# Shift terms moved to GpSimd behind batch 0, idle transposes and gates reordered, and layer 2 of two more units as three products, in a fused graph-attention and expert kernel

## The chip, the cores and the metric

The kernel runs on the 8 cores of one Trainium2 chip, all with the same program and different rows of the graph. The metric is the time of the slowest core, in device microseconds (us); lower is better. The median of three runs before the change is 98.4 us.

## The reference

For 8 batches of 1024 nodes with 128 features:

```
n  = layernorm(x)
h  = n @ W.T
e  = leaky_relu(h @ a_left [:, None] + h @ a_right [None, :], 0.2)
e  = where(adj == 0, -1e9, e)
x1 = x + softmax(e) @ h
z  = layernorm(x1)
w  = softmax(mean over the 8 batches of z @ Wr + br)            # one weight per node and expert
h1 = relu(bn1(z @ W1[e] + b1));  h2 = relu(bn2(h1 @ W2[e] + b2))  # 8 experts
out = x1 + sum over e of w[e] * (h2 @ Wo[e] + bo[e])
```

Each core computes 128 of the 1024 rows for all 8 batches: attention from its 128 rows to all 1024 nodes, then the 8 experts on its 8 x 128 tokens.

## The kernel before

**Head.** One transfer (`front`) brings the small parameters and the first half of batch 0's x; SP then issues the second half, and x and adjacency of the batches in turn. VectorE (DVE) centres W (`Wc`, L797); TensorE (PE) makes from it the two score vectors (L1075 to L1077), ScalarE (ACT) copies them out (`wr_b` L544, `Wc_views`). GpSimd (POOL) takes the inverse roots for both batch norms by a `pow`: L408 for layer 2 (`bn_s[:, E:]`, then L410, which releases `s2_ready`), and L411 for layer 1 (`bn_s[:, 0:E]`), ahead of the first `rstd(0)`. DVE makes the additive terms of layer 2 in `second_shifts` (L654 to L664), four instructions on 8 columns each, between the two halves of batch 0's statistics. PE fills idle time with `keep_warm(n)` (L919), n matmuls of the identity with itself, 2 records each.

**Attention loop.** For each batch b: DVE takes the statistics of all nodes (`batch_stats`, L630, four instructions) and the dot products with the score vectors (`node_sums`, L636, eight, and `own_sum`); POOL makes variance, inverse root (`rstd`, L352 and L362), `r_kept` (L370), `l_col` (L377) and the scaled x (`scaled`, L384); PE spreads the scores over the rows (`row_scores`, L899 and L903); ACT turns the adjacency into a mask (L462) and takes the sloped part (`rising`, L472); DVE takes score and maximum (L671); ACT the exponential (L481); PE transposes and multiplies (L928, L941, L949). Each engine's order is written out by hand; semaphores join them. SP reloads an adjacency slot when the mask that read it is done.

**Hand-over.** After batch 7's attention: `copy_attT`, `project`, `residual` (L681), statistics, POOL's `rstd2(3)` (L391), normalise, token transposes, router logits, the softmax over experts, and eight transposes (L1119) that spread the route over the partitions (`route_b`). PE starts units in between. ACT rounds W2 in `second_weights_hi` and POOL takes the rests in `second_weights_lo`, in two halves.

**Experts.** A unit k is expert k % 8 with token half k // 8; there are 16. A product of precision float32 is made either as one fp32 matmul or as three products of rounded parts (hi x hi, lo x hi, hi x lo). Layer 1 (L991 to L993) is three products for all units; layer 2 (L1008 as one, L1013 to L1016 as three) is three for the units in `SPLIT2`, 4 to 14; layer 3 for those in `SPLIT`, 2 to 13. A tick of PE is layer 1 of one unit, layer 3 of earlier ones, and layer 2 of the unit before. ACT applies layer 1's relu (L512), the early units' layer-2 relu (L519) and the roundings (L454: `round_a1`, `round_gated` in the order `cast_in`); DVE the gate (L731: relu and route weight) and the remainders (`remainder1` L754, `remainder2` L762). The last unit goes in quarters (L1037 to L1049, L771, L780), and two stores of the second half end the kernel; the first half (`output(0)`, L786) is stored from tick 9 on.

Of the kernel before, what the change touches and what calls it, by code (L numbers as in the profile page):

```python
# [8 lines left out]
P = 128  # L9
# [23 lines left out]
def gat_moe(nc, front, x_pairs, adj, weights, out):  # L33
# [14 lines left out]
    with ctx:  # L48
# [201 lines left out]
        def half(h):  # L250
            return slice(h * HALF, (h + 1) * HALF)
# [26 lines left out]
        SPLIT = range(2, LAST - 1)  # L278
        SPLIT2 = list(range(4, LAST))
        W2_PARTS = [half(1), half(0)]  # L280

        def cast_in(tick):

            return {7: [2, 3], 8: [4, 5], 9: [6, 7], 10: [8]}.get(tick, [tick - 2] if tick > 10 else [])

        def w2_part(e):
            return 1 if e >= E // 2 else 2

# [52 lines left out]
        def _(pool):  # L341
# [37 lines left out]
            def scaled(b):  # L379
                pool.wait_ge(n_rstd_ready, b + 1)  # L380

                if b >= XS_SLOTS:
# [3 lines left out]
                   ALU.mult).then_inc(xs_ready, 1)  # L386

            def rstd2(q):
                pool.wait_ge(x1_var_ready, q + 1)
                two = slice(2 * q, 2 * q + 2)  # L390
                tt(x1_rstd[:, two], x1_var[:, two], minus_half[:, 0:2], ALU.pow).then_inc(x1_rstd_ready, 1)  # L391
# [17 lines left out]
            pool.wait_ge(bn_step, 2)  # L409
            tt(bn_s[:, E:], bn_s[:, E:], pair[1][:, E:], ALU.mult).then_inc(s2_ready, 1)  # L410
            tt(bn_s[:, 0:E], bn_t[:, 0:E], minus_half[:, 0:E], ALU.pow).then_inc(bn_step, 1)  # L411
            for b in range(2):
                rstd(b)
                node_scores(b)
                own_score(b)
            scaled(0)
            for b in range(2, B + 1):
                if b < B:
                    rstd(b)
                    node_scores(b)  # L420
                    own_score(b)
                scaled(b - 1)
                if b in (4, 6):
                    rstd2((b - 4) // 2)
# [15 lines left out]
            weights_lo(1)  # L440
            second_weights_lo(0)
            rstd2(3)
            pool.wait_ge(shift_T_psum_read, 1)
# [4 lines left out]
            pool.wait_ge(gate_ready, 4)  # L448
            second_weights_lo(1)

        @block.scalar
        def _(act):
# [122 lines left out]
            tokens_hi(2)  # L575
            relu1(1)
            second_weights_hi()
            copy_attT(B - 1)
            relu1(2)
            relu2(0)  # L580
# [39 lines left out]
        def _(dve):  # L620
# [27 lines left out]
            def own_sum(b):  # L648
# [3 lines left out]
                dot(b, 0, wl_b, xw_one[:], l_raw[:, b:b + 1]).then_inc(lw_ready, 1)  # L652

            def second_shifts():  # L654

                dve.wait_ge(bn_step, 2)
                v.tensor_tensor(bn_t[:, E:], pair[2][:, E:], pair[3][:, E:], ALU.subtract).then_inc(t2_step, 1)
                dve.wait_ge(t2_step, 1)
                dve.wait_ge(s2_ready, 1)
                v.tensor_tensor(bn_t[:, E:], bn_t[:, E:], bn_s[:, E:], ALU.mult).then_inc(t2_step, 1)  # L660
                dve.wait_ge(t2_step, 2)
                v.tensor_tensor(bn_t[:, E:], bn_t[:, E:], pair[4][:, E:], ALU.add).then_inc(t2_step, 1)
                dve.wait_ge(t2_step, 3)
                v.tensor_scalar(neg_t2[:], bn_t[:, E:], -1.0, None, ALU.mult).then_inc(t2_step, 1)  # L664

# [73 lines left out]
            def last_weights_hi():  # L739
                dve.wait_ge(w_loaded[2], 16)  # L740
                v.tensor_copy(wo_hi[:], w_raw[:, 2]).then_inc(wo_hi_ready, 1)

            def round_a1(k):
                j = SPLIT2.index(k)
                dve.wait_ge(a1_ready, k + 1)
                v.tensor_copy(a1_hi[:, j % 2], a1[:, k % A1_SLOTS]).then_inc(a1_hi_ready, 1)

# [49 lines left out]
            v.tensor_scalar(Wc[:], W_sb, W_mean[:, 0:1], None, ALU.subtract).then_inc(W_step, 1)  # L797
            second_shifts()
            batch_stats(0, range(TP // 2, TP))
# [43 lines left out]
            tokens_lo(2)  # L843
            last_weights_hi()
            residual(B - 1)
            x1_statistics(3)
            x1_variance(3)
            normalise(3)
            tokens_lo(3)

# [13 lines left out]
            dve.wait_ge(t2_step, 4)  # L864
            for k in range(LAST):
                gate(k)
                if k == 3:
                    remainder1(6)
                if 3 <= k <= 7:
                    remainder2(k - 1)  # L870
                if k in (4, 6):
                    remainder1(7 if k == 4 else 8)
                if k == 7:
                    remainder2(7)
                if k in (7, 8):
                    remainder1(k + 2)
                if k == 9:
                    output(0, y_ready)
                if 10 <= k < LAST - 1:
                    remainder1(k + 1)  # L880
                if 8 <= k < LAST - 1:
                    remainder2(k)
            output(1, y_before_last)
            last_gate()
            last_output()

        @block.tensor
        def _(pe):
# [183 lines left out]
            pe.wait_ge(ident_ready, 1)  # L1072
            keep_warm(5)
            pe.wait_ge(W_step, 3)
# [3 lines left out]
            second_scales()  # L1078
            keep_warm(3)

# [98 lines left out]
```

## Time and profile before

| | before |
|---|---|
| median of three runs | 98.4 us (98.37 to 98.7) |
| the profiled execution's own time | 98.57 us |
| its span, slowest core (core 3) | 96.8 us |
| spans of the eight cores | 94.8 to 96.8 us |
| busy: PE, DVE, ACT, POOL | 88.3, 77.3, 74.2, 53.7 us |
| granted TensorE clock, mean | 1.00 |
| DMA: mean of the span | 111 GB/s, nearly all before 36 us |

The span runs from the first to the last instruction of the slowest core; the execution's own time is 1.8 us longer. The page shows three stages: up to 15 us a head with idle engines, to about 50 us the attention loop with DVE and ACT near 10 tenths busy, and to 94 us the experts with PE at 9 tenths or more in each slice. Matmuls are pipelined, so a busy PE can hide short waits; those show with its weight loads (PEld).

### The profile page before, as it was taken

To read this page: it belongs to the slowest core of one execution; us is meant where nothing else is said; L and a number is where in the kernel's file an instruction comes from. 1 tells how busy PE (TensorE), PEld (TensorE's weight loads), DVE (VectorE), ACT (ScalarE), POOL (GpSimd) and SP (SyncE) were. 2 spreads that over 40 slices of the span, in tenths; PEclk is the share of its full clock that TensorE was granted. 3 is DMA by queue.
4 is the path that set the end of the run, shared out by engine and by line. 5 is a ranking of instruction groups with operands and counts; after the bars stand their busy time and mean duration, and the time that the engine had idled before them with its cause. 6 is when DMAs were issued, how large, how long until landed. Compare 5 with 4: busy or idle time off the path is not lost.

```text
span 96.8 us, 1846 instructions; the slowest of 8 cores (94.8 to 96.8 us)
## 1 busy us (share of the span) xinstructions
PE 88.3 (91%) x524; PEld 73.3 (76%) x524; DVE 77.3 (80%) x293; ACT 74.2 (77%) x132; POOL 53.7 (56%) x72
## 2 busy tenths in 40 slices
PE   3669699798999999999999999999999999999980
PEld 3559588697989898999788876778577688578760
DVE  0159948999999999999596715489599999999970
ACT  5016448999998999999988986899988784998500
POOL 4099795798889888989998895900600000000000
PEclk9999999999999999999999999999999999999999
DMA  1999999989979991000000000000000000200003
GB/s 24 268 312 330 296 332 300 256 247 290 312 279 234 283 372 58 7 0 0 0 0 7 0 0 0 0 0 0 0 0 0 7 0 3 112 0 0 0 0 108
DMA packets 3322, 10.73 MB, mean 111 GB/s; under 512 B 368, under 2 KB 624, under 8 KB 3312
## 3 DMA queue, kind: packets, MB, share of 16 engines
q1 hardware_dynamic: 3312, 10.62, 36.0%
q8 instruction: 4, 0.07, 0.3%
q14 instruction: 6, 0.05, 0.2%
HBM read 10.09 MB, written 0.52 MB: 110 GB/s over the span
## 4 chain that ended last, share of the span: by engine, by line
PE 39%; DVE 30%; ACT 10%; issue 9%; POOL 6%; DMA 4%; DVEq 0%; ACTq 0%
DVE y_out L636 8%; DVE score L671 7%; DVE n_stats L630 7%; PE bank L941 4%; DMA front_sb<-front 4%; ACT slope_part L472 4%; PE bank L1008 4%; PE bank L991 3%; PE bank L993 3%; PE bank L992 3%; PE bank L1030 2%; PE bank L1013 2%; PE bank L1016 2%; PE bank L899 2%; PE bank L1027 2%
## 5 line engine op out<-in xcount | busy, mean ns | idle before, releaser
L941 PE MATMUL bank<-probsT,xs 128*128 128x128 f32 x128 | 16.1, 279 | 1.3 <-ACT probsT L454 1.3
L941 PEld LDWEIGHTS bank<-probsT,xs 128*128 128x128 f32 x128 | 15.0, 192 | 2.2 <-issue 1.7
L384 POOL TENSOR_TENSOR xs<-front_sb,n_rstd 128x1024 f32<-128x1024 f32 x8 | 15.7, 1964 | 0.2 <-issue 0.2
L636 DVE CUSTOM_DVE_ANT_0 y_out<-front_sb,wr_b 128x128 f32<-128x128 f32 x64 | 14.6, 284 | 0.0
L362 POOL TENSOR_TENSOR n_rstd<-n_var,minus_half 128x8 f32<-128x8 f32 x8 | 14.1, 1764 | 0.7
L512 ACT ACTIVATE a<-bank,bn_t,bn_s 128x512 f32<-128x512 f32 x16 | 12.3, 771 | 1.9 <-PE bank L993 1.8
L472 ACT ACTIVATE slope_part<-bank,l_col 128x512 f32<-128x512 f32 x16 | 10.1, 690 | 2.8 <-PE bank L903 2.7
L630 DVE BATCH_NORM_STATS2 n_stats<-front_sb 128x6 f32<-128x256 f32 x32 | 11.7, 411 | 0.0
L899 PE MATMUL bank<-ident,r_kept 128*128 128x128 f32 x64 | 10.4, 292 | 0.8 <-POOL r_kept L370 0.8
L671 DVE CUSTOM_DVE_ANT_0 score<-bank,slope_part 128x1024 f32<-128x1024 f32 x8 | 9.7, 1216 | 1.5 <-ACT slope_part L472 1.5
L481 ACT ACTIVATE probs<-score,neg_max 128x1024 f32<-128x1024 f32 x8 | 9.2, 1152 | 1.3 <-DVE neg_max L671 1.3
L899 PEld LDWEIGHTS bank<-ident,r_kept 128*128 128x128 f32 x64 | 8.2, 148 | 1.9 <-POOL r_kept L370 1.1
L462 ACT ACTIVATE mask<-adj_t,big 128x1024 bf16<-128x1024 int32 (+1 forms) x9 | 9.4, 1061 | 0.0
L762 DVE TENSOR_TENSOR a_lo<-a_g,a_hi 128x512 fp32r<-128x512 f32 x12 | 8.3, 689 | 1.4 <-ACT a_hi L454 1.0
L454 ACT ACTIVATE a_hi<-a_g 128x512 fp32r<-128x512 f32 x12 | 7.4, 627 | 2.4 <-DVE a_g L731 2.0
L454 ACT ACTIVATE probsT<-bank 128x512 f32<-128x512 f32 x16 | 8.7, 603 | 0.0
L928 PE MATMUL bank<-ident,probs 128*128 128x128 f32 x64 | 8.3, 273 | 0.0
L919 PE MATMUL bank<-ident 128*128 128x128 f32 x30 | 6.5, 396 | 1.6 <-POOL ident L347 1.6
L919 PEld LDWEIGHTS bank<-ident 128*128 128x128 f32 x30 | 6.3, 308 | 2.0 <-POOL ident L347 1.6
L754 DVE TENSOR_TENSOR a_lo<-a,a_hi 128x512 fp32r<-128x512 f32 x11 | 7.6, 689 | 0.2 <-ACT a_hi L454 0.2
L991 PE MATMUL bank<-xT_hi,w_hi 128*128 128x512 f32 x16 | 7.7, 482 | 0.0
L928 PEld LDWEIGHTS bank<-ident,probs 128*128 128x128 f32 x64 | 7.3, 141 | 0.1
(137 smaller groups left out, 201.1 us busy)
## 6 DMA issues: line engine op xcount, KB each, us to landing
adj_t<-adj SPq DMA_DIRECT2D x8, 512.0 KB, 7.0
front_sb<-x_pairs SPq DMA_DIRECT2D x7, 512.0 KB, 8.0
w_raw<-weights SPq DMA_DIRECT2D x3, 512.0 KB, 6.8
front_sb<-front SPq DMA_DIRECT2D x1, 384.0 KB, 3.8
front_sb<-x_pairs SPq DMA_DIRECT2D x1, 256.0 KB, 4.7
out_T<-y_out SPq DMA_DIRECT2D x1, 256.0 KB, 2.0
out_T<-y_out SPq DMA_DIRECT2D x2, 128.0 KB, 1.8
```

The costliest lines, as they stand in the source:

```text
L362: tt(n_rstd[:, b % 3], n_var[:, b % 2], minus_half[:, 0:T], ALU.pow).then_inc(n_rstd_ready, 1)
L384: tt(xs[:, b % XS_SLOTS].rearrange("p (t e) d -> p t e d", e=2), pair_view(x_t[:, b % X_SLOTS]), n_rstd[:, b % 3].rearrange("p (t e) -> p ...
L454: return nc.scalar.activation(dst, src, ACT.Copy)
L472: nc.scalar.activation(slope_part[:, b % 2, half(h)], rb[:, half(h)], ACT.Relu, bias=l_col[:, b % 2:b % 2 + 1], scale=1.0 / KEEP).then_inc ...
L512: nc.scalar.activation(a1[:, k % A1_SLOTS], bank[:, k % 2], ACT.Relu, bias=bn_t[:, e:e + 1], scale=bn_s[:, e:e + 1]).then_inc(a1_ready, 1)
L630: last = v.bn_stats(n_stats[:, b % 2, t], x_t[:, b % X_SLOTS, t * 2 * D:(t + 1) * 2 * D])
L636: return v.tensor_tensor_reduce(products, pair_view(x_t[:, b % X_SLOTS])[:, t // 2, t % 2], weights, 1.0, 0.0, ALU.mult, ALU.add, out)
L671: v.tensor_tensor_reduce(score[:, b % 2], rb, slope_part[:, b % 2], -(1.0 - SLOPE), 3e38, ALU.add, ALU.min, neg_max[:, b % 2:b % 2 + 1]).t ...
L899: mm(rb[:, t * P:(t + 1) * P], r_kept[:, b % 2, t:t + 1].to_broadcast([P, P]), ident[:], start=(t % 4 == 0), stop=False, is_transpose=True)
L919: mm(bank[:, 5, 0:P], ident[:], ident[:], start=True, stop=True)
L928: last = nc.tensor.transpose(bank[:, 2 + h, t * P:(t + 1) * P], probs[:, b % 2, q * P:(q + 1) * P], ident[:])
L941: last = mm(attT_ps, xs[:, b % XS_SLOTS, t], probsT[:, b % 2, t * P:(t + 1) * P], start=(t == 0), stop=(t == T - 1))
```

## The change

1. POOL: `bn_s[:, 0:E]`'s `pow` (L411) stands behind batch 0's `rstd`, `node_scores` and `own_score`. DVE's `second_shifts` is taken from the head and runs on POOL behind `scaled(2)`.
2. PE: `keep_warm` ahead of the first product grows from 5 to 8; the one behind `second_scales` shrinks from 3 to 1.
3. Layer 2 of units 2 and 3 is three products. Their roundings and remainders run on DVE, ahead of `residual(7)` and behind `normalise(3)`. W2 is rounded in three parts: experts 4 to 7, then 2 and 3, then 0 and 1 (the last part's rest behind gate 3, as before).
4. ACT: `relu1(2)` stands ahead of `second_weights_hi` and `copy_attT(7)`; `round_gated(6)` moves from tick 9 to 8.
5. DVE: gates 4, 6 move ahead of the remainders that stood before them; `output(0)` moves from tick 9 to behind the last full gate, and `output(1)` behind `last_gate`.

```
-        SPLIT2 = list(range(4, LAST))
-        W2_PARTS = [half(1), half(0)]
+        SPLIT2 = list(range(2, LAST))
+        W2_PARTS = [half(1), slice(2 * P, 4 * P), slice(0, 2 * P)]
-            return {7: [2, 3], 8: [4, 5], 9: [6, 7], 10: [8]}.get(tick, [tick - 2] if tick > 10 else [])
+            return {7: [2, 3], 8: [4, 5, 6], 9: [7], 10: [8]}.get(tick, [tick - 2] if tick > 10 else [])
-            return 1 if e >= E // 2 else 2
+            return 1 if e >= E // 2 else 2 if e >= 2 else 3
# POOL: second_shifts as on DVE before, with nc.gpsimd, then
+            rstd(0)
+            node_scores(0)
+            own_score(0)
             tt(bn_s[:, 0:E], bn_t[:, 0:E], minus_half[:, 0:E], ALU.pow).then_inc(bn_step, 1)
-            for b in range(2):
-                rstd(b)
-                node_scores(b)
-                own_score(b)
+            rstd(1)
+            node_scores(1)
+            own_score(1)
             scaled(0)
...
                 scaled(b - 1)
+                if b == 3:
+                    second_shifts()
...
             second_weights_lo(0)
+            second_weights_lo(1)
             rstd2(3)
...
             pool.wait_ge(gate_ready, 4)
-            second_weights_lo(1)
+            second_weights_lo(2)
# ACT
             relu1(1)
+            relu1(2)
             second_weights_hi()
             copy_attT(B - 1)
-            relu1(2)
# DVE
             v.tensor_scalar(Wc[:], W_sb, W_mean[:, 0:1], None, ALU.subtract).then_inc(W_step, 1)
-            second_shifts()
             batch_stats(0, range(TP // 2, TP))
...
             last_weights_hi()
+            round_a1(2)
+            remainder1(2)
             residual(B - 1)
             x1_statistics(3)
             x1_variance(3)
             normalise(3)
+            round_a1(3)
+            remainder1(3)
             tokens_lo(3)
...
+            for k in range(4):
                 gate(k)
+            remainder1(6)
+            gate(4)
+            remainder2(2)
+            remainder2(3)
+            remainder1(7)
+            gate(5)
+            gate(6)
+            remainder2(4)
+            remainder2(5)
+            remainder1(8)
+            gate(7)
+            remainder2(6)
+            remainder1(9)
+            remainder2(7)
+            for k in range(8, LAST - 1):
+                gate(k)
+                if k == 8:
+                    remainder1(10)
+                if k >= 10:
+                    remainder1(k + 1)
+                remainder2(k)
+            gate(LAST - 1)
+            output(0, y_ready)
+            last_gate()
             output(1, y_before_last)
-            last_gate()
             last_output()
# PE
-            keep_warm(5)
+            keep_warm(8)
...
             second_scales()
-            keep_warm(3)
+            keep_warm(1)
```

## Rows read from the trace of the kernel before

**Rows 1.** Spans of two cores, us, with their mean granted clock.

```profile
core 2: 95.1 us, clock 1.000
core 3: 96.8 us, clock 1.000
```

**Rows 2.** Timeline of core 3's head: start, us, engine, line, operation [idle before it].

```profile
5.76 0.79 PE L1075 MATMUL bank<-Wc,front_sb 128*128 128x128 f32 x2 [1.66 <-DVE Wc L797]
...
6.59 0.28 ACT L544 ACTIVATE wr_b<-bank 128x128 f32<-128x128 f32 x1 [4.58 <-PE bank L1075]
6.74 1.64 POOL L411 TENSOR_TENSOR bn_s<-bn_t,minus_half 128x8 f32<-128x8 f32 x1
7.37 0.75 DVE L630 BATCH_NORM_STATS2 n_stats<-front_sb 128x6 f32<-128x256 f32 x2
8.04 0.27 DVE L636 CUSTOM_DVE_ANT_0 y_out<-front_sb,wr_b 128x128 f32<-128x128 f32 x1
8.88 1.78 POOL L362 TENSOR_TENSOR n_rstd<-n_var,minus_half 128x8 f32<-128x8 f32 x1
...
10.99 1.97 PE L899 MATMUL bank<-ident,r_kept 128*128 128x128 f32 x8 [0.76 <-POOL r_kept L370]
...
14.79 1.23 DVE L671 CUSTOM_DVE_ANT_0 score<-bank,slope_part 128x1024 f32<-128x1024 f32 x1 [1.53 <-ACT slope_part L472]
```

**Rows 3.** Timeline of core 2's head, same columns.

```profile
10.16 1.34 ACT L462 ACTIVATE mask<-adj_t,big 128x512 bf16<-128x512 int32 x2 [1.16 <-DMA adj_t<-adj]
10.41 1.09 PE L899 MATMUL bank<-ident,r_kept 128*128 128x128 f32 x8 [1.27 <-POOL r_kept L370]
11.81 1.27 ACT L472 ACTIVATE slope_part<-bank,l_col 128x512 f32<-128x512 f32 x2 [0.31 <-PE bank L903]
13.11 1.23 DVE L671 CUSTOM_DVE_ANT_0 score<-bank,slope_part 128x1024 f32<-128x1024 f32 x1 [0.43 <-ACT slope_part L472]
```

**Rows 4.** Timeline of POOL on core 3: one round of the loop, two chained small operations.

```profile
24.09 0.20 POOL L370 TENSOR_TENSOR r_kept<-r_raw,n_rstd 128x8 f32<-128x8 f32 x1 [0.18 <-POOL n_rstd L362]
26.57 0.20 POOL L352 TENSOR_SCALAR n_var<-n_stats 128x8 f32<-128x8 f32 x1 [0.27 <-DVE n_stats L630]
28.80 0.20 POOL L370 TENSOR_TENSOR r_kept<-r_raw,n_rstd 128x8 f32<-128x8 f32 x1 [0.18 <-POOL n_rstd L362]
50.50 0.20 POOL L430 TENSOR_TENSOR bn_t<-bn_t,bn_s 128x8 f32<-128x8 f32 x1
50.78 0.20 POOL L432 TENSOR_TENSOR bn_t<-bn_t,front_sb 128x8 f32<-128x8 f32 x1
```

**Rows 5.** Timeline of core 3 between attention and experts.

```profile
56.62 0.28 ACT L454 ACTIVATE attT<-bank 128x128 f32<-128x128 f32 x1 [0.39 <-PE bank L941]
57.77 0.35 DVE L681 SCALAR_TENSOR_TENSOR x<-bank,row_rcp,front_sb 128x128 f32<-128x128 f32 x1 [2.19 <-PE bank L949]
63.66 0.85 PEld L1119 LDWEIGHTS bank<-ident,route 128*128 128x128 f32 x8 [0.31 <-DVE route L860]
```

**Rows 6.** The chain that ended last: start, us, what (one matmul form each).

```profile
59.56 0.86 PE bank L1008 x2
...
64.75 0.23 PE bank L1013
```

**Rows 7.** Waits between 64 and 92 us, core 3: total, times, longest.

```profile
PEld bank L1030 <- DVE a_lo L762: 1.1, 3, 0.5
...
DVE a_lo L762 <- ACT a_hi L454: 1.0, 1, 1.0
PEld bank L1013 <- DVE a_g L731: 0.5, 1, 0.5
PEld bank L1016 <- DVE a_lo L754: 0.4, 1, 0.4
```

**Rows 8.** Timeline of core 3's tail.

```profile
91.55 0.69 DVE L786 TENSOR_TENSOR y_out<-bank,yc_T 128x512 f32<-128x512 f32 x1
93.71 0.79 DVE L780 TENSOR_TENSOR y_out<-bank,y_out 128x256 f32<-128x256 f32 x2 [0.68 <-PE bank L1049]
```

More of the change, by code:

```diff
@@ L386, in scaled, with second_shifts @@
                    ALU.mult).then_inc(xs_ready, 1)
+            def second_shifts():
+                tt(bn_t[:, E:], pair[2][:, E:], pair[3][:, E:], ALU.subtract).then_inc(t2_step, 1)
+                pool.wait_ge(t2_step, 1)
+                pool.wait_ge(s2_ready, 1)
+                tt(bn_t[:, E:], bn_t[:, E:], bn_s[:, E:], ALU.mult).then_inc(t2_step, 1)
+                pool.wait_ge(t2_step, 2)
+                tt(bn_t[:, E:], bn_t[:, E:], pair[4][:, E:], ALU.add).then_inc(t2_step, 1)
+                pool.wait_ge(t2_step, 3)
+                nc.gpsimd.tensor_scalar(neg_t2[:], bn_t[:, E:], -1.0, 1.0, ALU.mult, ALU.mult).then_inc(t2_step, 1)
             def rstd2(q):
@@ L652, in own_sum @@
                 dot(b, 0, wl_b, xw_one[:], l_raw[:, b:b + 1]).then_inc(lw_ready, 1)
[L654 to L664, printed above, removed]
             def scores(b):
@@ L745, in round_a1 @@
                 dve.wait_ge(a1_ready, k + 1)
+                if j >= 2:
+                    dve.wait_ge(z2_ready, SPLIT2[j - 2] + 1)
                 v.tensor_copy(a1_hi[:, j % 2], a1[:, k % A1_SLOTS]).then_inc(a1_hi_ready, 1)
@@ L864, in _ @@
             dve.wait_ge(t2_step, 4)
-            for k in range(LAST):
+            for k in range(4):
                 gate(k)
[L867 to L879, printed above, removed]
+            remainder1(6)
[17 more added lines that the diff above has]
+                if k >= 10:
                     remainder1(k + 1)
-                if 8 <= k < LAST - 1:
-                    remainder2(k)
+                remainder2(k)
+            gate(LAST - 1)
+            output(0, y_ready)
+            last_gate()
             output(1, y_before_last)
-            last_gate()
             last_output()
```

## The prediction, on record before the changed kernel ran

> **What bounds the kernel now.** I read four views in this order.
>
> First the spans of the cores: they differ by 2 us although all run the same program, and core 2 ends 1.7 us ahead of core 3 [rows 1]. Then the timelines of the heads say why. The first score (L671) starts at 14.79 us on core 3 and at 13.11 on core 2 [rows 2, 3]. From there to the end it is 96.8 - 14.79 = 82.0 us on core 3 and 95.1 - 13.11 = 82.0 on core 2: whatever the head is late, the whole kernel is late, and the time is set by the core with the latest first score. On core 3 the eight transposes of L899 take 1.97 us, on core 2 1.09: TensorE was at the lower of its two levels on core 3 (1.2 GHz) and at the higher (2.4 GHz) on core 2. From the start of L899 to the score it is 14.79 - 10.99 = 3.80 us at the lower level and 13.11 - 10.41 = 2.70 at the higher [rows 2, 3].
>
> Third, the head's chain on core 3 [rows 2]: POOL's `pow` L411 ends at 8.38, only then comes batch 0's inverse root (8.88 to 10.66), and 0.33 us later PE starts at 10.99. DVE goes on with the statistics only at 7.37, behind `second_shifts` and its waits for POOL, so that the dot products start late too (8.04), and it stands idle 1.53 us ahead of the score. Nothing on DVE waits between 8.04 and 13.26 (14.79 less the idle 1.53): 5.22 us of work.
>
> Fourth, the waits of the expert stage: PE's weight loads there wait 1.1 + 0.5 + 0.4 = 2.0 us for DVE's remainders and a gate, while DVE itself waits once 1.0 us for a rounding of ACT [rows 7].
>
> **The head.** L411 leaves the chain ahead of batch 0, and `second_shifts` leaves DVE. The statistics' second half then waits for `Wc` (5.7, since it released PE at 5.76) and for its transfer, which lies somewhere between that and 7.37; up to 6.1 it costs nothing, as its 0.75 us then end before 6.87, and I take that end. `wr_b` ends at 6.87, so the dot products start at 6.95, 1.09 earlier. POOL is free of L410 at about 6.8; variance and root take what they took, L352 about 0.3 and L362 1.78, so `r_kept` is at about 9.0 and PE starts L899 at 9.25, 1.75 us earlier [rows 2].
>
> Three chains then race to the first score. (a) DVE's own work: 6.95 + 5.22 = 12.2. (b) PE and ACT from L899: 9.25 + 2.70 = 11.95 at the higher level, 9.25 + 3.80 = 13.05 at the lower. (c) The mask: on core 2 it starts when the adjacency lands, at 10.16, takes 1.34, then the sloped part needs 1.27 with PE already done, and 0.08 to the score: 12.85 [rows 3]. On core 3 the mask isn't late. So the slowest core has its first score at about 12.85 in place of 14.79: **-1.9 us**. Two other bounds: 12.2 if no core's adjacency is late (-2.6), and 13.1 if one is still at the lower level there (-1.7).
>
> The level itself: before, PE stands 1.66 us idle ahead of L1075 [rows 2], behind `keep_warm(5)`. The three more are 6 records, at the lower level 1.97 / 8 = 0.25 us each: 1.5 of the 1.66 us are filled, and PE is then busy without a gap to the end of `row_scores(0)`. Core 2 reached the higher level after less than that [rows 3]. I take the higher level for all cores. Beside the rows, the Trainium skill, TensorE: Matmul & The Clock Gate (Part 4: PE-mode transpose), says that transpose-mode matmuls don't count as PE activity for the gate. By that rule the 16 transposes of `second_scales` and `row_scores` bring nothing and two of three real matmuls between them are gone, which would leave all cores low; core 2's higher level directly behind the eight transposes of `second_scales` speaks neither way, as real matmuls went before. It is the second rival below.
>
> **Does the loop keep the gain?** L411's 1.64 us now lies between batch 0 and batch 1 on POOL: `own_score(0)` ends near 9.4, L411 at 11.0, then `rstd(1)`, so `r_kept(1)` comes at 13.3 where row_scores(1) may first use it at 12.2 + 1.2 = 13.4 (after the score). Behind it are `l_col(1)` and `scaled(0)`, and for those waits ACT and PE, with room of 0.1 us on core 3 and more on others. A round from `r_kept` to `r_kept` is 28.80 - 24.09 = 4.71 us, of which POOL waits 0.27 for DVE's statistics: its own work is 4.44, and it has 0.3 us of room in each round. `second_shifts` on POOL is four operations at the pitch of 50.78 - 50.50 = 0.28 [rows 4], 1.1 us, behind `scaled(2)`. Queued behind it: `rstd(4)`, `r_kept(4)`, `l_col(4)`, for which PE and then ACT wait. Adding the rounds up from 13.3 and from 12.2, `r_kept(4)` comes at 13.3 + 3 x 4.44 + 1.1 = 27.7 and is first of use at the end of score 3, at 12.2 + 3 x 4.71 + 1.2 = 27.5, or later, as the rounds with a pair's statistics are longer. So the cover is thin but holds: 0 us; without it 1.1 us at worst. SP's queue gains from earlier masks: the adjacency slots are reissued earlier. The data of batches 2 to 7 lay ready before. 0 us.
>
> **Hand-over, 55 to 64 us (times of core 3 before).** Layer 2 of units 2 and 3 costs PE 3 x 0.23 = 0.70 in place of 0.86 each [rows 6]: -0.3 on PE. But the chain over `residual(7)` ends this stage, since the route transposes L1119 were released by DVE [rows 5]. ACT now does `relu1(2)` ahead of `copy_attT(7)`, which stood idle 0.39 before it; by my count the copy starts at 57.0 and not 56.62. PE's fp32 layer 2 of unit 0 (0.86) runs meanwhile, so that I estimate 0.1 of it as exposed in `residual(7)`. Unit 2's rounding and remainder on DVE fall in the 2.19 us in which it waited ahead of `residual(7)` [rows 5]. POOL's `rstd2(3)` waits for one more part of W2: another 0.1 by estimate. Unit 3's work on DVE lies where it waits for ACT's copy of the tokens. So the route comes 0.2 us later and PE's saving is spent waiting for it: **+0.2 us** (bounds: -0.3, all of PE's saving; +0.5, with `copy_attT` fully exposed).
>
> **Experts.** From L1119 on I set the instructions of both engines out at the pitches of the trace: 0.23 a product of PE [rows 6], and for DVE what a gate or a remainder takes, 0.6 to 0.7. The 1.0 us in which DVE waited for ACT's rounding of gate 2 [rows 7] now holds gate 4. DVE is 0.6 us ahead from there: remainders 3 and 5 come 0.5 to 0.6 earlier, against waits of at most 0.5, so two of the three waits of L1030 vanish. `round_gated(6)` in tick 8 costs ACT nothing on the path (layer 1's relu of unit 9 +0.1). Then `output(0)` (0.69) no longer stands between gates 9 and 10. The wait of 0.5 ahead of layer 2 of unit 11 hangs on gate 9 through ACT's rounding and relu; I leave 0.2 of it. After that nine products a tick (2.08 us) leave DVE 0.1 to 0.2 of room, as before. Sum: **-0.9 us** (bounds: 0, if PE waits as long for other remainders; -2.0, all waits gone).
>
> **Tail.** `output(0)` now lies between gate 14 and `last_gate`, as `output(1)` did (91.55, 0.69) [rows 8]; the same cover. `output(1)` moves behind `last_gate` into the time that DVE waited for the last product (0.68), and 0.69 just overfills it: **+0.1 us**. The first half's store now runs some 2 us ahead of the last two and is done by then.
>
> **Sum.** -1.9 + 0.2 - 0.9 + 0.1 = -2.5 us against the profiled execution's 98.57: 96.1. That execution lies 0.17 above the median 98.4, so the median after is **95.9 us**.
>
> **Rivals.**
> 1. *The forecast*: head, small loss, expert gain as above. 95.9. Chance 0.6.
> 2. *The lower level stays through `row_scores(0)`*: score at 13.05, and `keep_warm(7)`, 14 records at 0.25 less overlap, 3.0 us, then ends at 14.9, 0.7 us behind the first score's end (14.2), so batch 1 is late too: 0.7 worse than the forecast. 96.6. For it: core 3 of before. Against: the longer busy stretch. Chance 0.12.
> 3. *The experts give nothing back*: DVE was near full there and only its order changes; ACT's roundings or new waits take the place of the old. 95.9 + 0.9 = 96.8. Chance 0.15.
> 4. *POOL becomes the bound of the loop*: `second_shifts` and L411 are late by their whole 1.1 us. 97.0. Chance 0.07.
> 5. *Slower*: PE falls to the lower level in the loop, since it now waits for the mask (10.2 to 10.9 us) behind a shorter `keep_warm`. Eight records cost 1.97 - 1.09 = 0.88 us more at the lower level [rows 2, 3]; a batch has at least 32 (8 row transposes, 8 of the probabilities, 16 of the product with the nodes): +3.5 a batch. One whole batch decides it: 95.9 + 3.5 = 99.4. Against: core 2's L899 stood 1.27 us idle and ran at the higher level. Chance 0.03.
> The rest, 0.03, is a larger gain, to 95.
>
> **Range.** 95.0 (no late adjacency, -0.6, and a little more of the waits) to 97.1 (rival 4). A measurement of this kernel can tell about 0.5% from no change, 0.5 us. Faster by more: 0.94; within: 0.02; slower: 0.04.
>
> **What would show it.** L411 behind `l_col`; L899 at about 9.2 us on the slowest core with 1.1 us for eight; first scores of all cores between 12 and 12.9 and the spans within 1 us of each other; 82.0 - 0.6 = 81.4 us or less from the first score to the end. In the waits: L1030's total under 0.5. L1119 0.2 us later after the first score than before (48.9 us). Wrong would be: a wait of the mask or of DVE for a transfer above 0.5 us behind batch 1, POOL without idle time from 25 to 35 us and ACT waiting for it, or an expert stage as long as before, 63.66 to 91.3.

## The result and the profile after

The changed kernel is slower: 99.31 us (median of 4 runs, 99.18 to 99.48) against 98.39 us for the kernel before on the same chip (98.13 to 98.7), a ratio of 1.0084 with a 95% interval of 1.0051 to 1.0118. The prediction was 95.9 us, between 95.0 and 97.1. The profiled execution took 99.48 us against 98.57 before, so it shows the difference: 0.91 us. Its slowest core is now core 6; core 3's row answers to [rows 1]. In some executions the cores of one die run at a lower granted clock and take longer: the ratios leave such executions out, and of run `b`, where nearly all were so, only cores 4 to 7 are read.

```profile
core 2: 97.2 us, clock 1.000
core 3: 97.2 us, clock 1.000
...
core 6: 97.7 us, clock 1.000
```

The spans now lie within 0.8 us (96.9 to 97.7; before 2 us). To find where the time went I cut the execution of the slowest core at four instructions of VectorE that both kernels have (the first and the last score, `residual(7)` and the route); each number is a difference of two starts in the timelines.

| stretch, us | before, core 3 | after, core 6 | change |
|---|---|---|---|
| start to first score | 14.79 | 13.54 | -1.25 |
| first score to last (eighth) score | 34.32 | 34.41 | +0.09 |
| last score to `residual(7)` | 8.66 | 9.89 | +1.23 |
| `residual(7)` to the route | 5.60 | 7.04 | +1.44 |
| route to the end (experts, tail) | 33.43 | 32.82 | -0.61 |

The hand-over, on which the prediction put +0.2 us, costs 2.67. Timeline of core 6 after, the rows that answer to [rows 5] (start us, us, engine, line, operation [idle before <- releaser]):

```profile
54.70 1.27 POOL L410 TENSOR_TENSOR w_lo<-w_raw,w_hi 128x512 fp32r<-128x512 f32 x1
54.73 1.51 DVE L752 CAST a_hi<-a 128x512 fp32r<-128x512 f32 x1 [0.31 <-ACT a L528]
55.92 2.59 POOL L406 TENSOR_TENSOR w_lo<-w_raw,w_hi 128x512 fp32r<-128x512 f32 x2
56.28 1.64 DVE L760 TENSOR_TENSOR a_lo<-a,a_hi 128x512 fp32r<-128x512 f32 x1
57.84 0.34 DVE L685 SCALAR_TENSOR_TENSOR x<-bank,row_rcp,front_sb 128x128 f32<-128x128 f32 x1
...
60.24 0.42 DVE L752 CAST a_hi<-a 128x512 fp32r<-128x512 f32 x1
60.47 2.43 POOL L463 TENSOR_TENSOR wo_lo<-w_raw,wo_hi 128x1024 fp32r<-128x1024 f32 x1 [0.61 <-DVE xn L709]
60.69 2.75 DVE L760 TENSOR_TENSOR a_lo<-a,a_hi 128x512 fp32r<-128x512 f32 x1
63.37 0.41 DVE L715 TENSOR_TENSOR xT_lo<-bank,xT_hi 128x256 fp32r<-128x256 f32 x1
...
65.02 0.42 DVE L752 CAST a_hi<-a 128x512 fp32r<-128x512 f32 x1
...
65.47 0.69 DVE L760 TENSOR_TENSOR a_lo<-a,a_hi 128x512 fp32r<-128x512 f32 x1
```

The last two rows are the same two operations for unit 4, alone: 0.42 and 0.69 us. For unit 2 they take 1.51 and 1.64, for unit 3 the remainder takes 2.75. No row shows a wait: the time stands as duration. Each long one lies beside a subtraction of GpSimd and ends 0.3 to 0.6 us behind it: the remainder of unit 3 at 60.69 + 2.75 = 63.44, GpSimd's `wo_lo` at 60.47 + 2.43 = 62.90. The lengthening is (1.51 - 0.42) + (1.64 - 0.69) + (2.75 - 0.69) = 4.10 us, of which VectorE's idle time there hid a part. The page shows it as a mean: 920 ns for a remainder, and 689 in the kernel before.

```profile
L760 DVE TENSOR_TENSOR a_lo<-a,a_hi 128x512 fp32r<-128x512 f32 x13 | 12.0, 920 | 0.6 <-ACT a_hi L470 0.4
```

The head did what was forecast, with one input worse. Core 6, answering to [rows 2, 3]:

```profile
8.91 0.20 POOL L370 TENSOR_TENSOR r_kept<-r_raw,n_rstd 128x8 f32<-128x8 f32 x1
...
9.17 1.09 PE L915 MATMUL bank<-ident,r_kept 128*128 128x128 f32 x8 [1.16 <-POOL r_kept L370]
9.21 1.64 POOL L425 TENSOR_TENSOR bn_s<-bn_t,minus_half 128x8 f32<-128x8 f32 x1
10.90 1.33 ACT L478 ACTIVATE mask<-adj_t,big 128x512 bf16<-128x512 int32 x2 [2.43 <-DMA adj_t<-adj]
...
12.24 1.27 ACT L488 ACTIVATE slope_part<-bank,l_col 128x512 f32<-128x512 f32 x2
...
13.54 1.23 DVE L675 CUSTOM_DVE_ANT_0 score<-bank,slope_part 128x1024 f32<-128x1024 f32 x1 [1.71 <-ACT slope_part L488]
```

The root (now L425) lies behind `l_col`, the eight transposes start at 9.17 and take 1.09 us. Then everything waits for the adjacency, which landed at 10.90 on this core (10.16 in [rows 3], from which chain (c) was reckoned).

Core 4 differs. TensorE stood idle for 1.92 us ahead of the same eight transposes, and they took 1.66 us:

```profile
9.76 1.66 PE L915 MATMUL bank<-ident,r_kept 128*128 128x128 f32 x8 [1.92 <-POOL r_kept L370]
```

The granted clock there was 0.57 from 10 to 11 us and 0.50 from 11 to 13, the lower of the two levels, and it was back at 1.00 by 14 us. With its adjacency at 10.12 this core has its first score at 13.24, about 0.4 us later than the same sum gives at the higher level (10.12 + 2.69 = 12.81, an estimate).

On the leading cores the work goes on with a surprise; VectorE's first dot product of batch 2 on core 3:

```profile
13.71 1.90 POOL L384 TENSOR_TENSOR xs<-front_sb,n_rstd 128x1024 f32<-128x1024 f32 x1
...
14.92 0.83 DVE L652 CUSTOM_DVE_ANT_0 y_out<-front_sb,wr_b 128x128 f32<-128x128 f32 x1
```

It takes 0.83 us where the others take 0.28, beside GpSimd's scaling `xs`, and ends behind it. In the kernel before the longest of core 3's 64 dot products takes 0.325 us. From first to second score it is 4.93 us on this core, 4.39 or 4.40 on cores 4, 6 and 7.

The waits of core 6 from 64 to 98 us (total, times, longest), answering to [rows 7]:

```profile
PEld bank L1135 <- DVE route L869: 0.9, 1, 0.9
...
PEld bank L1046 <- DVE a_lo L768: 0.4, 2, 0.2
...
PEld bank L1032 <- DVE a_lo L760: 0.4, 1, 0.4
```

Layer 3's weight loads wait 0.4 us in place of 1.1. And the tail, answering to [rows 8]:

```profile
93.79 0.68 DVE L792 TENSOR_TENSOR y_out<-bank,yc_T 128x512 f32<-128x512 f32 x1
...
94.64 0.79 DVE L786 TENSOR_TENSOR y_out<-bank,y_out 128x256 f32<-128x256 f32 x2 [0.16 <-PE bank L1065]
```

### The profile page after: what moved, and what is told of

The parts are those of the page before. It is cut to its first block, busy times and chain, and to the rows that moved or that the text cites. A ratio compares the mean times of both kernels' runs of the same rounds, so it can differ in the third digit from the quotient of the medians.

```text
span 97.7 us, 1860 instructions; the slowest of 8 cores (96.9 to 97.7 us)
## 1 busy us (share of the span) xinstructions
PE 85.9 (88%) x524; PEld 71.3 (73%) x528; DVE 83.0 (85%) x293; ACT 74.0 (76%) x133; POOL 55.3 (57%) x77
## 4 chain that ended last, share of the span: by engine, by line
DVE 35%; PE 35%; ACT 10%; DMA 9%; issue 6%; SPq 1%; POOL 1%; DVEq 0%; ACTq 0%
DMA adj_t<-adj 9%; DVE y_out L652 8%; DVE score L675 7%; DVE n_stats L646 7%; DVE a_lo L760 3%; PE bank L1007 3%; PE bank L1046 3%; PE bank L1044 3%; PE bank L1043 3%; PE bank L1029 3%; PE bank L1032 3%; PE bank L1008 3%; PE bank L1009 3%; ACT slope_part L488 3%; PE bank L1030 3%
## 5 line engine op out<-in xcount | busy, mean ns | idle before, releaser
L760 DVE TENSOR_TENSOR a_lo<-a,a_hi 128x512 fp32r<-128x512 f32 x13 | 12.0, 920 | 0.6 <-ACT a_hi L470 0.4
L915 PE MATMUL bank<-ident,r_kept 128*128 128x128 f32 x64 | 9.6, 275 | 2.0 <-POOL r_kept L370 1.2
L488 ACT ACTIVATE slope_part<-bank,l_col 128x512 f32<-128x512 f32 x16 | 10.1, 689 | 0.1
L915 PEld LDWEIGHTS bank<-ident,r_kept 128*128 128x128 f32 x64 | 7.3, 137 | 2.9 <-POOL r_kept L370 1.3
L406 POOL TENSOR_TENSOR w_lo<-w_raw,w_hi 128x256 fp32r<-128x256 f32 (+1 forms) x3 | 3.7, 1250 | 7.1 <-DVE a_g L735 7.1
L935 PE MATMUL bank<-ident 128*128 128x128 f32 x32 | 5.9, 353 | 1.6 <-POOL ident L347 1.6
```

The costliest lines, as they stand in the source:

```text
L488: nc.scalar.activation(slope_part[:, b % 2, half(h)], rb[:, half(h)], ACT.Relu, bias=l_col[:, b % 2:b % 2 + 1], scale=1.0 / KEEP).then_inc ...
L760: v.tensor_tensor(a1_lo[:, j % 2], a1[:, k % A1_SLOTS], a1_hi[:, j % 2].bitcast(F32), ALU.subtract).then_inc(a1_lo_ready, 1)
L915: mm(rb[:, t * P:(t + 1) * P], r_kept[:, b % 2, t:t + 1].to_broadcast([P, P]), ident[:], start=(t % 4 == 0), stop=False, is_transpose=True)
```

## The experiments

The theory, called P in the expectations: a VectorE instruction that reads two tensors from SBUF (and the casts and tensor-scalar operations between SBUF buffers) and a GpSimd instruction that reads SBUF don't run at once; one stands until the other is through. Its rivals differ by run: the added instructions' own length, TensorE's clock, the order of the work. Each kernel shares its runs of the kernel before with those of its chip. Where a run has a median and a ratio, the ratio decides.

**Which part costs.** Four kernels: the changed one without the products of units 2 and 3, and the kernel before with one part of the change each.

```diff
 a_units23_single (from the changed kernel)
-        SPLIT2 = list(range(2, LAST))
+        SPLIT2 = list(range(4, LAST))     # W2 in two parts again
-            round_a1(2); remainder1(2)      # and those of unit 3
 c_before_plus_23: the kernel before with these lines, W2 in three parts and
   relu1(2) ahead of the roundings, as in the changed one
 f_before_plus_head: with root, second_shifts, keep_warm(8), keep_warm(1)
 g_before_plus_order: with cast_in and the gates' order, outputs too
```

> The changed kernel with part 3 undone alone: layer 2 of units 2 and 3 is one fp32 product again, W2 is rounded in two halves, and DVE no longer rounds and subtracts for these units; head, gate order and relu1(2) stay as changed. Theory P (the long DVE instructions of part 3, 1.5 to 2.8 us in place of 0.4 to 0.7, block each other with POOL's subtractions, and the router chain waits for them): from residual(7) to the route about 5.6 us as before the change in place of 7.0, residual(7) itself 1.2 us earlier after the last score; the kernel about 2.5 us faster than changed, 96.8 us. Rival Q (the delay comes from relu1(2) and the roundings of ACT ahead of copy_attT(7)): no more than 0.5 us of it comes back, 98.8. Rival R (the expert order costs it): nothing comes back, 99.3.

Measured: 97.33 us, ratio 0.9918 (0.9882 to 0.9954). The loss is gone, though the gain is 0.5 us short of what was expected. `relu1(2)` still stands ahead of `copy_attT(7)` here, so it isn't what cost the time.

> The kernel before with part 3 alone (units 2 and 3 as three products, W2 in three parts, relu1(2) ahead of the roundings). Theory P: route 2.7 us later after the last score than before, expert stage as before: 98.4 + 2.7 = 101.1 us. Rival Q: the same size, but without any DVE instruction of L754's form above 1 us. By the prediction on record: 98.6.

Measured: 101.05 us, ratio 1.0295 (1.0252 to 1.0339). The two stretches of the hand-over are 9.90 and 7.04 us, as in the changed kernel; in `a` they are 8.66 and 5.60.

> The kernel before with the head alone (root behind batch 0, second_shifts on POOL, keep_warm 8 and 1). Theory S (first scores at 12 to 13.5 us, then the first dot product of batch 2 blocked by POOL's scaled(0) on the cores that are ahead, so that the second score gains only 1.2 us on the slowest core): 98.4 - 1.2 = 97.2 us, first dot of batch 2 0.8 to 1.0 us. By the prediction on record: 98.4 - 1.9 = 96.5.

Measured: 97.43 us, ratio 0.9915 (0.9884 to 0.9946), near the expected.

> The kernel before with the order alone (gates ahead of remainders, round_gated(6) a tick earlier, output(0) behind the last full gate). If the parts add up: from the route to the end 0.65 us less than before, 97.75 us. By the prediction on record 0.8 less, 97.6. Rival: the gain hangs on the late start of the stage in the changed kernel, and alone it gives nothing, 98.4.

Measured: 98.5 us, ratio 1.0006 (0.997 to 1.0042): missed. The order alone gives nothing; the route-to-end stretch stays at 33.3 to 33.6 us. So the loss is all in part 3 of the change (units 2 and 3, with W2 in three parts), the gain all in the head, and the shorter expert stage of the changed kernel (32.8 to 33.0 us) needs another explanation. The timeline of `g` (core 2) has it:

```profile
68.45 0.68 DVE L754 TENSOR_TENSOR a_lo<-a,a_hi 128x512 fp32r<-128x512 f32 x1
68.61 1.68 POOL L395 TENSOR_TENSOR w_lo<-w_raw,w_hi 128x512 fp32r<-128x512 f32 x1 [5.74 <-DVE a_g L731]
...
69.05 1.78 DVE L731 SCALAR_TENSOR_TENSOR a_g<-front_sb,neg_t,route_b 128x512 f32<-128x512 f32 x1
```

Gate 4, moved into VectorE's 1.0 us of idle time, takes 1.78 us in place of 0.74: the idle time was where GpSimd's rest of W2 ran. The filling pays what it fills.

**The mechanism by itself.** `m` adds two instructions to the kernel before, whose results nothing uses, at the place where unit 3's work stands in the changed kernel:

```diff
             normalise(3)
+            x1f = x1[:].rearrange("p q d e -> p (q d e)")
+            v.bn_stats(W_stats[:], x1f[:, 0:256]).then_inc(probe, 1)
+            v.tensor_tensor(y_out[:, 512:768], x1f[:, 0:256], x1f[:, 512:768], ALU.subtract).then_inc(probe, 1)
             tokens_lo(3)
```

> The kernel before with two extra DVE instructions whose results go nowhere, put where DVE waits behind normalise(3) and POOL runs wo_lo: first the statistics of 256 columns (one input in SBUF), then a subtraction of 256 columns with both inputs in SBUF. Theory P: the statistics take their usual 0.42 us, the subtraction (0.35 to 0.42 us by size) lasts until wo_lo ends, 1.5 us or more, and tokens_lo(3), one input in PSUM and one in SBUF, is usual at 0.42 when its turn comes. Rival (any DVE instruction is slowed beside POOL): the statistics are long too. Rival (neither): all short.

Core 3:

```profile
59.64 0.42 DVE L851 BATCH_NORM_STATS2 W_stats<-x 128x6 f32<-128x256 f32 x1
59.87 2.36 POOL L448 TENSOR_TENSOR wo_lo<-w_raw,wo_hi 128x1024 fp32r<-128x1024 f32 x1 [0.61 <-DVE xn L706]
59.98 2.53 DVE L852 TENSOR_TENSOR y_out<-x 128x256 f32<-128x256 f32 x1
...
62.44 0.41 DVE L712 TENSOR_TENSOR xT_lo<-bank,xT_hi 128x256 fp32r<-128x256 f32 x1
```

The statistics (one input), begun beforehand, take their usual 0.42 us. The subtraction of 256 columns with two SBUF inputs takes 2.53, longer than one of 512 columns alone (0.69), and stands until GpSimd is through. `residual(7)` to route grows from 5.60 to 6.72 us; the single execution took 99.24 us.

`b` makes GpSimd's `wo_lo` wait until unit 3's remainder is done:

```diff
             pool.wait_ge(wo_hi_ready, 1)
+            pool.wait_ge(a1_lo_ready, 2)
```

> The changed kernel, in which POOL starts wo_lo (L463, 2.4 us) only when DVE's remainder of unit 3 is done; all of DVE's work stays. Theory P (the two block each other): that remainder takes 0.7 us in place of 2.75, tokens_lo(3) and the route come about 1.7 us earlier, and the kernel is 1.5 us faster than changed, 97.8 us. Rival (the remainder is long by itself, or from PE's or ACT's reads): it stays at 2.75 us, and the time at 99.3 or above.

Core 5:

```profile
60.24 0.69 DVE L761 TENSOR_TENSOR a_lo<-a,a_hi 128x512 fp32r<-128x512 f32 x1
61.07 2.39 POOL L464 TENSOR_TENSOR wo_lo<-w_raw,wo_hi 128x1024 fp32r<-128x1024 f32 x1 [1.66 <-DVE a_lo L761]
61.09 0.42 DVE L716 TENSOR_TENSOR xT_lo<-bank,xT_hi 128x256 fp32r<-128x256 f32 x1 [0.15 <-ACT xT_hi L471]
...
61.88 1.60 DVE L866 TENSOR_SCALAR logit_off<-logits,logit_max 128x8 f32<-128x8 f32 x1
```

The remainder is back at 0.69 us, the mechanism was right, but the expected 97.8 us wasn't (the fastest execution took 99.07): the stretch only falls from 7.04 to 6.65 us, because an operation on 8 columns (0.24 us in the kernel before) now takes 1.60, and the exponential of the route waits for it. `xT_lo`, of whose two inputs one is a bank of PSUM, takes 0.42 beside the same `wo_lo`.

These rows agree with the Trainium skill, SBUF — State Buffer (Who interferes with whom): VectorE and GpSimd have a pair of ports in common that one instruction holds to its end; a VectorE instruction with two SBUF inputs contends with a GpSimd instruction that reads SBUF, and one with at most one SBUF input, outside of the fast modes of copies and tensor-scalar operations, doesn't. `m` and `b` show both halves.

**The head.** `h` is `a` with the old warm-up lengths; `i` is `a` with the root one step later.

```diff
 h_a_keep_warm_5_3
-            keep_warm(8)      /  keep_warm(1)
+            keep_warm(5)      /  keep_warm(3)
 i_a_root_behind_scaled
             own_score(0)
-            tt(bn_s[:, 0:E], bn_t[:, 0:E], minus_half[:, 0:E], ALU.pow)
...
             scaled(0)
+            tt(bn_s[:, 0:E], bn_t[:, 0:E], minus_half[:, 0:E], ALU.pow)
```

> Part 3 undone as before in this series, and keep_warm back at 5 and 3 in place of 8 and 1. If the clock mattered to the head: L915's eight transposes of batch 0 take 1.97 us on some cores in place of 1.1 to 1.2, the slowest first score comes 0.5 to 1 us later and the kernel is 0.5 us slower than its twin with 8 and 1. If the transfer of the adjacency or DVE's own work bounds the first score: within 0.3 us of the twin.

Measured: 97.31 us, ratio 0.9907 (0.9875 to 0.9938): in time the same as `a`. In the rows it is not the same. The eight transposes of batch 0 take 1.09 us on all eight cores of `a`; with the shorter warm-up they take 1.50 to 1.81 us on five cores and 1.27 on a sixth. Core 0, then core 1:

```profile
10.16 1.74 PE L910 MATMUL bank<-ident,r_kept 128*128 128x128 f32 x8
...
11.14 1.33 ACT L477 ACTIVATE mask<-adj_t,big 128x512 bf16<-128x512 int32 x2 [2.02 <-DMA adj_t<-adj]
```

Core 0 had its adjacency at 9.73 and scored only at 13.52. But core 1, with 1.09 us for its transposes, waited for its adjacency until 11.14 and scored at 13.78, later than core 0. So the longer warm-up does raise TensorE's level, as forecast, and the late transfer hides it from the time. What it would be worth with an early adjacency on all cores wasn't measured.

> Part 3 undone, and the layer-1 root (L425, 1.64 us) moved on, behind scaled(0). Theory S: scaled(0) then ends 1.6 us earlier, ahead of batch 2's dot products; the first dot takes 0.27 us in place of 0.8 to 1.0, and the second score comes 0.5 us earlier on the cores that were blocked; the kernel 0.3 to 0.5 us faster than its twin, unless rstd(2), 0.7 us later, takes it back (r_kept(2) released PE 0.3 us ahead of need before), then within 0.2 us.

Measured: 97.81 us, ratio 0.9942 (0.9918 to 0.9966): no better than `a`. First to second score is 4.37 us on all cores now, but `xs` comes later afterwards and meets the dots of batch 3 (core 7):

```profile
18.99 1.91 POOL L384 TENSOR_TENSOR xs<-front_sb,n_rstd 128x1024 f32<-128x1024 f32 x1
19.28 1.77 DVE L651 CUSTOM_DVE_ANT_0 y_out<-front_sb,wr_b 128x128 f32<-128x128 f32 x1
```

Second to last score grows by 1.2 to 1.5 us on most cores.

**GpSimd's part of W2 in the experts.** All four start from `a`. `p` moves the rest of W2 behind gate 4, `r` halves it (three parts, two early, as in the changed kernel), `s` puts the halved rest beside a gate that reads a bank, `t` does so with both halves.

```diff
 p: -            pool.wait_ge(gate_ready, 4)
    +            pool.wait_ge(gate_ready, 5)
 r: -        W2_PARTS = [half(1), half(0)]
    +        W2_PARTS = [half(1), slice(2 * P, 4 * P), slice(0, 2 * P)]
    +            second_weights_lo(1)        # ahead of rstd2(3)
 s: r, and wait_ge(gate_ready, 6) ahead of the last part
 t: r's parts; part 1 behind wait_ge(gate_ready, 6), part 2 behind wait_ge(a1_lo_ready, 5)
```

> The changed kernel without the three products for units 2 and 3 and with W2 in two parts (as a_units23_single), and POOL's rest of W2 waits for gate 5 instead of gate 4, so that it starts beside gate 6, which reads a bank of PSUM and not SBUF. In a_units23_single that rest (1.67 us) lay beside gate 4's follower, which took 1.78 us instead of 0.74. Theory P (VectorE instructions with two SBUF inputs and GpSimd instructions that read SBUF exclude each other): that gate is back at 0.74, gate 6 keeps 0.74 although it lies beside the W2 rest, the remainder behind it pays what is left, 0.5 to 0.6 us; the stage from the route to the end 33.5 becomes 33.0 to 33.2, the time 97.33 becomes 96.9 to 97.1, ratio about 0.985. Rival (PE's waits come from the order of the instructions, the sharing costs the stage nothing): no change, 97.3. Second rival (the later W2 part holds up PE in layer 2): 97.5 or more, with a wait of PE for w_lo.

Measured: 98.08 us, ratio 0.9965 (0.9935 to 0.9994). I had miscounted the gates: the count 5 is reached by gate 4, not by gate 5, so the rest ran beside remainders 2 and 3 (core 0):

```profile
67.09 0.74 DVE L734 SCALAR_TENSOR_TENSOR a_g<-front_sb,neg_t,route_b 128x512 f32<-128x512 f32 x1
...
67.91 1.29 POOL L406 TENSOR_TENSOR w_lo<-w_raw,w_hi 128x512 fp32r<-128x512 f32 x1 [7.00 <-DVE a_g L734]
68.21 2.14 DVE L767 TENSOR_TENSOR a_lo<-a_g,a_hi 128x512 fp32r<-128x512 f32 x2 [0.38 <-ACT a_hi L469]
```

Gate 4 is back at 0.74, the pair of remainders takes 2.14 in place of 1.28. PE's wait for them is 1.4 us in total (0.9 on the same core of `a`, 1.1 on its slowest): the exclusion only chose a worse victim.

> The changed kernel without the three products for units 2 and 3, but with W2's low part still in three parts, two of them early. The last part is then half as long (1.1 us instead of 1.67). Theory P: the gate beside it loses 0.5 us less, PE's waits in the expert stage fall from 1.1 to about 0.4 us in total, and the stage from the route to the end is 32.9 to 33.1 us, as in the changed kernel, instead of 33.5; the hand-over pays up to 0.4 us if the second early part makes the offset root of the last x1 late. Time 96.8 to 97.2. Rival (the changed kernel's faster expert stage comes from the three products of units 2 and 3 or from its reordered gates): the stage stays at 33.5, time 97.3 to 97.6.

Measured: 96.92 us, ratio 0.9858 (0.9818 to 0.9898): with `s` below, from which it can't be told apart, the fastest kernel of this study that computes the whole result. Gate 4 takes 1.23 us and PE's wait at the remainders is 0.4 us; route to end is 32.9 us on core 0 against 33.5 in `a`. The hand-over is 8.69 + 5.67 us, 0.1 more than before the change, so the extra early part of W2 isn't what cost 2.67. The order alone gives nothing (`g`), and neither do the three parts under the old order: in `c`, which has them together with the products of units 2 and 3, the stretch from the route to the end is 33.4 to 33.6 us on all cores, with PE's waits at the remainders at 1.1 us as before. The changed kernel's gain in the experts needs both, the shorter rest of W2 and the new order.

> As r_a_w2_three_parts, but the last part of W2 (256 columns) waits until gate 5 is done (two gates later), so that it starts beside gate 6, whose tensor input is a bank of PSUM. Theory P: both run at once, gate 4 is back at 0.74 us (1.23 in r), gate 6 stays at 0.74, the part itself takes 0.65, no remainder is longer. The stage from the route to the end 32.9 becomes 32.6 to 32.9; 96.7 to 96.9 us, ratio 0.982 to 0.986. If the rule were that any two operations of the two engines exclude each other, gate 6 would take 1.2 to 1.4 us and the time would be as in r, 96.9 or above.

```profile
70.81 0.74 DVE L735 SCALAR_TENSOR_TENSOR a_g<-bank,neg_t,route_b 128x512 f32<-128x512 f32 x1
70.97 0.74 POOL L406 TENSOR_TENSOR w_lo<-w_raw,w_hi 128x256 fp32r<-128x256 f32 x1 [9.93 <-DVE a_g L735]
```

Core 2: the two run together, and gate 4 takes 0.74. Measured 97.06 us, ratio 0.985 (0.9812 to 0.9888), as `r`: VectorE, earlier by 0.5 us, now waits 0.42 us for ACT's rounding.

> As r_a_w2_three_parts, but neither of the two last parts of W2 is early: the first waits for gate 5 (beside gate 6), the second for the remainder ahead of gate 7 (beside gate 7); both gates read banks. Theory P: gates 4, 6 and 7 all take 0.74 us, and the hand-over has its old lengths on GpSimd (residual to route 5.60 instead of 5.67). 96.6 to 96.9 us, ratio 0.981 to 0.985, the same as the run beside it within what can be told. If each of the two parts lengthens the gate beside it by its own 0.65, PE waits for DVE about 1 us more in all and the time is 97.3 or above.

Measured: 98.19 us, ratio 0.9979 (0.9947 to 1.0011): a miss for another reason. The gates all take 0.74 us, but the last part ends at 73.68 + 0.72 = 74.40 us, and unit 8 needs it (core 2):

```profile
73.68 0.72 POOL L406 TENSOR_TENSOR w_lo<-w_raw,w_hi 128x256 fp32r<-128x256 f32 x1 [1.83 <-DVE a_lo L761]
...
74.47 0.19 PEld L1026 LDWEIGHTS bank<-a_hi,w_hi 128*128 128x128 f32 x1 [1.24 <-DVE a_g L736]
```

PE stood 1.24 us; the row names a gate, but the weight load starts 0.07 us behind GpSimd's part.

**How much of the hand-over is the exclusion.** `u` is the changed kernel, `v` is `r`; in both GpSimd writes where it otherwise subtracts:

```diff
-   tt(w2_lo[...], w_raw[:, 1, ...], w2_hi[...].bitcast(F32), ALU.subtract)
+   nc.gpsimd.memset(w2_lo[...].bitcast(F32), 0.0)
    # the same for wo_lo and for the second half of w1_lo
```

> The changed kernel, in which GpSimd's low parts of the second half of W1, of W2 and of Wo are filled with zeros (a write that reads no SBUF) in place of the subtractions: this leaves those low-order corrections of the weights out of the result. Everything else as in the changed kernel, with the three products of units 2 and 3. Theory P: the casts and remainders of units 2 and 3 take 0.42 and 0.69 us each; from the last score to residual 7 it is 8.7 to 9.0 us in place of 9.90, from there to the route 5.6 to 5.9 in place of 7.04; the kernel takes about 2.4 us less than the changed kernel, 96.6 to 97.0 us. Rival (VectorE's queue of four more instructions is the cost): 9.7 to 9.9 and 6.7 to 7.0 us stay, and the time is 98.5 or more.

> The control: r_a_w2_three_parts (no products of units 2 and 3) with the same zeros in place of GpSimd's subtractions. Theory P: the hand-over keeps its 8.66 and 5.60 us, since no long VectorE instruction lay beside a subtraction of GpSimd there; gate 4 goes from 1.23 to 0.74 us. 96.6 to 96.9 us. So u less v, which is what units 2 and 3 cost by their own work, is 0 to 0.4 us.

Measured: `u` 96.6 us, ratio 0.9809 (0.9777 to 0.9842); `v` 97.11 us, ratio 0.9878 (0.9831 to 0.9925). Timeline of `u`, core 1, to be laid beside that of core 6 after:

```profile
54.68 0.52 POOL L413 MEMSET w_lo<- 128x512 f32 x1
54.74 0.74 DVE L755 CAST a_hi<-a 128x512 fp32r<-128x512 f32 x1 [0.32 <-ACT a L531]
55.28 0.91 POOL L406 MEMSET w_lo<- 128x512 f32 x2
55.52 0.69 DVE L763 TENSOR_TENSOR a_lo<-a,a_hi 128x512 fp32r<-128x512 f32 x1
56.65 0.35 DVE L688 SCALAR_TENSOR_TENSOR x<-bank,row_rcp,front_sb 128x128 f32<-128x128 f32 x1 [0.44 <-PE bank L968]
...
59.27 1.11 POOL L466 MEMSET wo_lo<- 128x1024 f32 x1 [0.58 <-DVE xn L712]
59.52 0.69 DVE L763 TENSOR_TENSOR a_lo<-a,a_hi 128x512 fp32r<-128x512 f32 x1
...
62.10 0.23 DVE L872 TENSOR_SCALAR route<-route_e,route_rcp 128x8 f32<-128x8 f32 x1
```

The two cores have their last score at the same time, 47.95 us. From there to `residual(7)` it is 8.70 us here and 9.89 there, on to the route 5.45 and 7.04, and from the route to the end 32.8 in both. The control has 8.69, 5.60 and 32.9 (core 1). So the four instructions of units 2 and 3 cost nothing by their own length (5.45 is even 0.15 less than 5.60, which would fit PE's saving; that wasn't tested), and the exclusion costs 9.89 + 7.04 - 8.70 - 5.45 = 2.78 us. That `u` is 0.5 us faster than `v` where 0 to 0.4 us slower was expected is a miss: the hand-over accounts for 0.14 us of it, and behind the route the two take the same 32.8 to 33.1 us on their cores, so in the profiled executions the rest lies ahead of the last score.

## Why the prediction was wrong

The step that failed is the hand-over, "Unit 2's rounding and remainder on DVE fall in the 2.19 us in which it waited" and "Unit 3's work on DVE lies where it waits for ACT's copy of the tokens": +0.2 us, bounds -0.3 and +0.5. The places were right, and `u` shows that the work fits into them at its own durations; with 8.70 + 5.45 = 14.15 us against 14.26 before it lands within those bounds. What failed is the duration. The prediction writes none for these four instructions and takes for granted that they have the usual ones; 0.42 and 0.69 us are measured where GpSimd is idle, and here they stand where it subtracts. The exclusion was a term put at nothing without a reason. Measured: +2.67 us in place of +0.2. VectorE was idle there only as an engine; what it shares with GpSimd was in use by `w1_lo`, W2's parts and `wo_lo`. No rival held this: the one on the slower side was TensorE's lower level in the loop, which didn't come there (core 4, the one core with a mean below 1.000, had its lower level ahead of the first score and 1.00 from 15 us on).

- **The head, -1.9 us: mechanism right, size off.** Measured -1.25 us in the profiled execution, and `f` alone gives a ratio of 0.9915, 0.8 us (0.5 to 1.1) of the kernel. The mis-sized term is (c), the mask: 12.85 was reckoned from an adjacency at 10.16. With 10.90 the same sum gives 10.90 + 1.34 + 1.27 + 0.08 = 13.59, and the row says 13.54. Over ten profiles of kernels with the changed head the latest of eight masks starts anywhere from 10.1 to 11.4 us (11.36 in `a`, with a first score at 14.17). The head is now bound by a transfer that varies. Its other chains came in as said: of the seven cores whose adjacency was early, six score at 12.0 to 12.8, and core 4 at 13.24.
- **The clock in the head: right on most cores, worth nothing in the time.** L915 takes 1.09 us on six cores, 1.22 on core 3 and 1.66 on core 4; before, three cores had 1.97. `h` shows that the longer warm-up did it, and that the time is the same without it. "I take the higher level for all cores" failed on core 4, where rival 2's lower level came (13.24 against its 13.05); a core with a later adjacency hid it. In the kernel before the level is read from the durations (1.97 against 1.09) alone: the profile's granted clock says 1.00 on core 3 in that stretch.
- **The loop, 0: held.** 34.41 us against 34.32 on the slowest core; `second_shifts` on GpSimd costs nothing. What I hadn't seen is that an earlier start brings `xs` beside the dot products: the leading cores lose 0.5 to 0.7 us in the second round, and `i` shows the same collision, moved.
- **The experts and the tail, -0.9 + 0.1: sum near, reason wrong.** Measured -0.61. I credited the order; `g` gives 0 for it. "The 1.0 us in which DVE waited for ACT's rounding of gate 2 now holds gate 4" is true, but gate 4 grew through GpSimd's W2 part, by 1.04 us in `g` and by 0.49 with the halved part. The gain came from the order and the halved part together (`g`, `c` and `r`), and the third part of W2 I had booked as a cost alone (+0.1). The waits of layer 3 fell to 0.4 us, as "under 0.5" asked. The tail held: 0.16 us of wait left of 0.68.
- **The sum** with the measured terms is -1.25 + 0.09 + 2.67 - 0.61 = +0.90, the difference of the two spans, against +0.91 between the times of the two profiled executions.

## What to carry to other kernels

Before work is moved into an idle stretch of VectorE, look at what GpSimd does in that stretch: instructions with two SBUF inputs, casts and tensor-scalar operations there end when GpSimd's does (a cast also where GpSimd only writes), while those with a PSUM input or a single one keep their time. Such a collision shows as a duration, not as a wait; compare the durations of the same instruction form over the kernel. Where it can't be moved away, GpSimd's instruction can be cut shorter or laid beside a VectorE operation on a bank, as long as its result is still in time.

## What the runs showed of the hardware

- The loser stands for the rest of the other's instruction, whatever its own size: 8 columns took 1.60 us (0.24 alone), 128 columns 1.77 (0.28), 256 columns 2.53.
- It works both ways: GpSimd's part of W2 took 1.68 us in `g` and 1.29 in `p`, where VectorE was idle as it began. In `g` the gate took 1.78.
- Writes without reads disturb casts, not remainders: beside zeros written by GpSimd a remainder took its 0.69 us. The cast that began 0.06 us behind the 0.52 us of zeros took 0.74 in place of 0.42 and ended 0.28 us behind them (54.74 + 0.74 = 55.48 against 54.68 + 0.52 = 55.20), as it ended 0.27 us behind the subtraction in the changed kernel. So a cast stands for a write too.
- Not every GpSimd instruction that reads SBUF disturbs to the same degree: on core 6 dot products of 0.28 us ran beside the 1.64 us of the root L425 (9.21 to 10.85, 8 columns) with no lengthening. Whether that is for its few columns or for the kind of operation stays open.
